# Scan stage of a convolution and Mamba block: the next block's first products of u and B ahead of the seventh step

**Trace summary.** One profiled execution on the slowest core, in us unless ns is written; L12 is line 12 of the kernel. 1 busy time (PEld: TensorE's weight loads), 2 busy tenths in 40 slices (PEclk: granted clock), 3 DMA queues, 4 the chain that ended last, 5 costly groups with the idle time before them and its releaser, 6 DMA issues.

```text
span 6110.9 us, 108145 instructions
## 1 busy us (share of the span) xinstructions
PE 5496.7 (90%) x30032; PEld 2150.9 (35%) x30032; DVE 4603.6 (75%) x6380; ACT 3617.4 (59%) x4214; POOL 4926.9 (81%) x2397
## 2 busy tenths in 40 slices
PE   7999998787799999788779999988878999997896
PEld 2222222455222222245522222234553222222554
DVE  6888882897688888288768888828876888882887
ACT  4676665444476767545447676754544766665454
POOL 4999994798499999488849999948984999994888
PEclk9999999898899999989889999998988999998898
DMA  3000000000300000000030000000002000000000
GB/s 70 0 0 0 0 0 1 1 0 0 70 0 0 0 0 0 1 1 0 1 70 0 0 0 0 0 1 1 0 10 60 0 0 0 0 0 1 1 0 14
DMA packets 34769, 46.75 MB, mean 8 GB/s; under 512 B 5664, under 2 KB 30368, under 8 KB 34464
## 3 DMA queue, kind: packets, MB, share of 16 engines
q1 hardware_dynamic: 34592, 44.47, 3.2%
HBM read 10.63 MB, written 8.39 MB: 3 GB/s over the span
## 4 chain that ended last, share of the span: by engine, by line
PE 68%; DVE 13%; issue 10%; ACT 4%; POOL 2%; DMA 1%; SPq 1%; DVEq 0%; ACTq 0%; POOLq 0%
PE ps L472 20%; PE ps L447 16%; PE ps L457 13%; DVE arena L1242 4%; PE ps L676 3%; PE ps L713 3%; DVE arena L1136 3%; DVE arena L1266 3%; PE ps L600 2%; PE ps L490 2%; ACT ps L1005 1%; DVE ps L1257 1%; PE ps L630 1%; PE ps L574 1%; PE ps L585 1%
## 5 line engine op out<-in xcount | busy, mean ns | idle before, releaser
L1136 DVE TENSOR_REDUCE arena<-ps 128x1 f32<-128x512 f32 x3840 | 2477.7, 686 | 543.0 <-PE ps L447 541.1
L903 ACT ACTIVATE arena<-ps 128x1024 f32<-128x1024 f32 x2048 | 2080.9, 1024 | 1080.8 <-PE ps L457 1046.0
L1374 POOL TENSOR_TENSOR arena<-arena 128x1024 f32<-128x1024 f32 x640 | 1509.2, 2358 | 312.9 <-ACT arena L903 210.6
L1378 POOL TENSOR_TENSOR arena<-arena 128x1024 f32<-128x1024 f32 x640 | 1550.2, 2422 | 50.1
L472 PE MATMUL ps<-arena 128*32 128x512 f32 x8192 | 1489.2, 605 | 38.6 <-POOL arena L1378 38.6
L475 PE MATMUL ps<-arena,cst 128*32 128x512 f32 x2816 | 1471.4, 605 | 0.0
L447 PE MATMUL ps<-arena 96*128 (+1 forms) x3840 | 1386.0, 384 | 24.0 <-DVEq L1155 21.4
L457 PE MATMUL ps<-arena 98*128 (+1 forms) x4096 | 1229.6, 382 | 8.9 <-ACT arena L903 5.1
L1416 POOL TENSOR_TENSOR arena<-arena 128x1024 f32<-128x1024 f32 x440 | 837.0, 1924 | 196.2 <-DVE ps L1257 191.2
L447 PEld LDWEIGHTS ps<-arena 96*128 (+1 forms) x3840 | 369.4, 96 | 1450.2 <-issue 587.0
L1005 ACT ACTIVATE ps<-ps 128x1024 f32<-128x1024 f32 x448 | 431.2, 1006 | 668.2 <-PE ps L676 667.9
(11 more groups left out here) (127 smaller groups left out, 4764.7 us busy)
## 6 DMA issues: line engine op xcount, KB each, us to landing
arena<-arena SPq DMA_DIRECT2D x192, 128.0 KB, 3.5
x<-x_in SPq DMA_DIRECT2D x16, 512.0 KB, 7.8
out<-arena SPq DMA_DIRECT2D x16, 512.0 KB, 7.1
arena<-arena SPq DMA_DIRECT2D x256, 1.0 KB
cst<-consts_in SPq DMA_DIRECT2D x1, 2000.5 KB, 8.3
arena<-raw_in SPq DMA_DIRECT2D x1, 192.0 KB, 8.3
```

Of the source, the lines that this page charges most:

```text
L903: nc.scalar.activation(p32[:, u % NB, :], src, ACT.Exp, scale=SCALE).then_inc(s_p32, 1)
L1136: nc.vector.tensor_reduce(mx[:, m:m + 1], ps[:, bank, :], AX.X, ALU.max).then_inc(s_red, 1)
L1374: nc.gpsimd.tensor_tensor(acc[:, g % ACCS, :], p32[:, u % NB, :], p32[:, (u + 1) % NB, :], ALU.add).then_inc(s_pair, 1)
L1378: nc.gpsimd.tensor_tensor(acc[:, g % ACCS, :], acc[:, g % ACCS, :], p32[:, (u + 2) % NB, :], ALU.add).then_inc(s_acc, 1)
```

**Timings so far.**

| | before |
|---|---|
| time, median of 3 runs | 6126.16 us (6111.8 to 6127.14) |
| the profiled execution | 6112.47 us, span 6110.9 us |
| TensorE matmul busy | 5496.7 us (90%) |
| VectorE busy | 4603.6 us (75%) |
| ScalarE busy | 3617.4 us (59%) |
| GpSimd busy | 4926.9 us (81%) |
| mean granted clock of TensorE | 0.944 |

**Task.**

```python
y = conv_general_dilated(x, conv_w, (1, 1), ((1, 1), (1, 1))) + conv_b
seq = y.reshape(B * H * W, TOKEN_NUM, GCN)            # 8 steps of 16 features
xz = einsum('nld,ed->nle', seq, in_proj_w)            # 32 + 32 channels
xi, z = split(xz, 2)
xc = silu(causal_conv1d(xi, conv1d_w) + conv1d_b)
dt, Bm, Cm = split(einsum('nld,ed->nle', xc, x_proj_w), [1, 1 + 16])
dt = softplus(einsum('nlr,dr->nld', dt, dt_proj_w) + dt_proj_b)
dA = exp(dt[..., None] * -exp(A_log))                 # 32 channels x 16 states
dBx = dt[..., None] * Bm[:, :, None, :] * xc[..., None]
def step(h, inp):
    a, b, c = inp
    h = a * h + b
    return h, sum(h * c[:, None, :], -1)
ym = (scan(step, 0, ...) + D * xc) * silu(z)
out = einsum('nld,ed->nle', ym, out_proj_w)
```

**Modification.** On TensorE, `b_columns` and `turn_u` of the next block move from behind the seventh `decay_rates` to ahead of it; to fit, `xi_half` moves ahead of the fourth, `c_columns` ahead of the sixth, one convolution tap ahead of the third, and the sums over states are cut at other places. On ScalarE the copies of u move ahead of the seventh `decays`. On VectorE the next block's products of step 0 move from behind the seventh `decayed` to ahead of it. No operation is added or removed.

```diff
@@ -781,48 +781,49 @@
                     other = 1 - par
                     decay_rates(S, par, 2)
                     if not last:
-                        conv(S + 1, 0, 6)
+                        conv(S + 1, 0, 7)
                     decay_rates(S, par, 3)
                     if not last:
-                        conv(S + 1, 6, 9)
+                        conv(S + 1, 7, 9)
                     if not first:
                         direct(S - 1, other, 1)
+                    if not last:
+                        turn(S + 1)
+                    if not first:
                         sum_4567(S - 1, other, 0, 1)
                     if not last:
-                        turn(S + 1)
+                        for n in range(2):
+                            xi_half(S + 1, n)
                     decay_rates(S, par, 4)
                     if not first:
-                        sum_4567(S - 1, other, 1, 2)
-                    if not last:
-                        for n in range(2):
-                            xi_half(S + 1, n)
+                        sum_4567(S - 1, other, 1, 5)
+                    if not last:
                         for n in range(2):
                             z_pair(S + 1, n)
-                    if not first:
-                        sum_4567(S - 1, other, 2, 3)
                     decay_rates(S, par, 5)
                     if not last:
                         for n in range(2):
                             dt_half(S + 1, other, n)
                     if not first:
-                        sum_4567(S - 1, other, 3, FOLDED)
+                        sum_4567(S - 1, other, 5, FOLDED)
+                    if not last:
+                        c_columns(S + 1, other)
                     decay_rates(S, par, 6)
-                    if not last:
-                        c_columns(S + 1, other)
                     if not first:
                         turn_y(S - 1, 0, not last)
                     direct(S, par, 0)
-                    sum_23(S, par, 0, 2)
-                    decay_rates(S, par, 7)
-                    if not last:
+                    sum_23(S, par, 0, 3)
+                    if not last:
+                        b_columns(S + 1, other)
                         for n in range(2):
                             turn_u(S + 1, n)
-                        b_columns(S + 1, other)
+                    decay_rates(S, par, 7)
+                    if not last:
                         decay_rates(S + 1, other, 1)
-                    sum_23(S, par, 2, 4)
+                    sum_23(S, par, 3, 5)
                     if not first:
                         turn_y(S - 1, 1, not last)
-                    sum_23(S, par, 4, FOLDED)
+                    sum_23(S, par, 5, FOLDED)
                     sum_1(S, par)
                     if not first:
                         out_project(S - 1, not last)
@@ -1043,9 +1044,9 @@
                         c_rows(S + 1, other)
                     if not first:
                         gated_rows(S - 1, 0)
+                    if not last:
+                        u_rows(S + 1, other)
                     decays(S, 7)
-                    if not last:
-                        u_rows(S + 1, other)
                     if not last:
                         decays(S + 1, 1)
                     if not first:
@@ -1305,12 +1306,13 @@
                             added(S, par, t)
                         if t < L - 2:
                             inputs(S, par, t + 1)
+                        elif t == L - 2 and not last:
+                            inputs(S + 1, other, 0)
                         if t == 1 and not first:
                             gate(S - 1, other, 0)
                         if t == 5 and not first:
                             gate(S - 1, other, 1)
                     if not last:
-                        inputs(S + 1, other, 0)
                         inputs(S + 1, other, 1)
                         dots(S + 1, other)
                 mblocks(dve, scan_block)
```

More of the change, by code:

```diff
@@ L783, in scan_block @@
                     if not last:
-                        conv(S + 1, 0, 6)
+                        conv(S + 1, 0, 7)
                     decay_rates(S, par, 3)
                     if not last:
-                        conv(S + 1, 6, 9)
+                        conv(S + 1, 7, 9)
                     if not first:
                         direct(S - 1, other, 1)
-                        sum_4567(S - 1, other, 0, 1)
                     if not last:
                         turn(S + 1)
-                    decay_rates(S, par, 4)
                     if not first:
-                        sum_4567(S - 1, other, 1, 2)
+                        sum_4567(S - 1, other, 0, 1)
                     if not last:
@@ L798, in scan_block @@
                             xi_half(S + 1, n)
+                    decay_rates(S, par, 4)
+                    if not first:
+                        sum_4567(S - 1, other, 1, 5)
+                    if not last:
                         for n in range(2):
                             z_pair(S + 1, n)
-                    if not first:
-                        sum_4567(S - 1, other, 2, 3)
                     decay_rates(S, par, 5)
@@ L807, in scan_block @@
                     if not first:
-                        sum_4567(S - 1, other, 3, FOLDED)
-                    decay_rates(S, par, 6)
+                        sum_4567(S - 1, other, 5, FOLDED)
                     if not last:
                         c_columns(S + 1, other)
+                    decay_rates(S, par, 6)
                     if not first:
@@ L814, in scan_block @@
                     direct(S, par, 0)
-                    sum_23(S, par, 0, 2)
+                    sum_23(S, par, 0, 3)
+                    if not last:
+                        b_columns(S + 1, other)
+                        for n in range(2):
+                            turn_u(S + 1, n)
                     decay_rates(S, par, 7)
                     if not last:
-                        for n in range(2):
-                            turn_u(S + 1, n)
-                        b_columns(S + 1, other)
                         decay_rates(S + 1, other, 1)
-                    sum_23(S, par, 2, 4)
+                    sum_23(S, par, 3, 5)
                     if not first:
                         turn_y(S - 1, 1, not last)
-                    sum_23(S, par, 4, FOLDED)
+                    sum_23(S, par, 5, FOLDED)
                     sum_1(S, par)
@@ L1045, in scan_block @@
                         gated_rows(S - 1, 0)
-                    decays(S, 7)
                     if not last:
                         u_rows(S + 1, other)
+                    decays(S, 7)
                     if not last:
```

**Estimate beforehand.** VectorE's recurrence was taken to set the scan's pace. Per block, 0.8 to 1.5 us won, plus 0.4, less 0.5, gave say 0.8; over 28 boundaries 22 us, so 6104 us, range 6078 to 6134.

**After the run.** Run time went down by 0.83%.

The changed kernel takes 6068.03 us (6067.95 to 6070.98, 4 runs), against 6119.25 us (6111.8 to 6127.14) for the kernel before, measured beside it: ratio 0.9917, 95% interval 0.99 to 0.9934. It is 51 us faster, more than twice the forecast of 22, and outside the range (6078 to 6134).

The account below looks back on a forecast made before the run.

Parts of the forecast that it names:

- step 7: Block boundary: next block's first products fill VectorE's 2.43 us wait for the last decays; 0.8 us won, nearer 1.5 at low clock.
- step 6: Finishing the sums of steps 4 to 7 sooner removes VectorE's 0.42 us wait before the products there.
- step 4: xi, 1.96 us, ahead of the fourth decay rates on TensorE starts them about 0.5 us late; VectorE has no slack.
- way to end slower: TensorE idles nearly 4 us before next block's first decay rates, clock falls, second step 2 us late; 6155 us; slower 0.14.

**Why the prediction was right in its direction and wrong in its size.**

**The cause.** The change fills VectorE's wait at the seventh step with useful work and closes TensorE's idle time there: VectorE's waits around that step went from 92.0 us (75.5 for the seventh decays, 16.5 for the next block's B and u) to 27.9 us over the 28 block boundaries (seven in each of four images), 64 us less. With the next block's first products put back behind the seventh multiplication on VectorE, and TensorE and ScalarE left in their new order, the waits were 86.7 us again and the kernel took 6093.34 us: half the gain was lost. With TensorE's idle time in the old order merely filled by a spare copy of B the kernel took 6096.38 us, 25 us less than before (16 us between the profiled executions), and the 16.5 us of waiting for B were gone: a part of the old wait was B and u made at 1.2 GHz. At the 24 boundaries that are not the first of an image every wait was then 2.43 us, 18 us less in sum than before. After the change TensorE made B, u and the seventh decay rates at a granted clock of 1.00 at every boundary. The two tests overlap and don't add up to a division of the 51 us.

**The step that failed: the size of step 7.** The prediction counted 9.2 us from the sixth addition to the dot products before, 8.4 after, 0.8 won, or 1.5 where the clock is low, and it added up 28 boundaries near the lower of the two. It took the 9.2 from one block, of 51.6 us, the shortest kind there is; the 28 blocks average 53.7 (1503.7 / 28) and go up to 55.6. Only 9 of the 28 boundaries took 9.2 us, at a granted clock of 1.00; at the other 19 the clock was 0.55 to 0.97 and the stretch took 10.2 to 11.1 us. So the waits at this place average 3.3 us before (92.0 / 28), not 2.43. After the change they average 1.0 (27.9 / 28), where 1.4 was said, and the overlap of consecutive pairs, 0.3 us, had been taken off the old sum and not off the new one: the timeline has 7.9 us (from 1176.80, where the sixth addition ends, to 1184.71), not 8.4, and 7.8 to 7.9 us at 24 of the boundaries, 7.0 to 7.4 at the first of each image. The win is 1.3 to 1.4 us where the clock had been full and 2.3 to 3.4 us elsewhere. So the term is 64.1 / 28 = 2.3 us a block in place of 0.8 to 1.5.

**Right: step 6.** 0.4 us a block was forecast for the products of step 6; the waits went from 9.6 us to 0, 0.34 a block (0.4 in every block but the first of an image, where there was none).

**Right in kind, too large: step 4.** xi ahead of the fourth decay rates was to cost 0.5 us; the waits there rose by 6.4 us, 0.23 a block.

**Right, and left out of the sum: what comes behind the seventh step.** The prediction named, as its way to end slower, that TensorE would idle nearly 4 us before the next block's first decay rates, that the clock would fall, and that the late sums would hold up the second step by 2 us. All of it happened, at half the size: idle 3.92 us, clock 0.50 in the 4.75 us behind it, waits of steps 1 and 2 from 13.2 to 39.5 us, 0.94 us a block. It belonged into the sum as a cost. That the clock does it was shown by filling that idle time with unused products: the waits fell to 10.1 us and the kernel to 6020.84 us. The low clock costs only where VectorE runs out of other work: with the next block's first products put back behind the seventh multiplication the idle time was 3.73 us and the first decay rates took 2.09 us too, yet the waits of steps 1 and 2 were 10.4 us.

The Trainium skill, page "TensorE: Matmul & The Clock Gate", Part 1, says that "the default state is throttled, and activity releases the throttle"; the runs agree: with the same useful work, in the same order, the mean granted clock of the execution was 0.951 and 0.963 with the filling.

**The sum, measured.** 64.1 at step 7 and 11.4 at step 6 (9.6 before its products, 1.8 before its multiplication), less 6.4 at step 4 and 26.3 at steps 1 and 2, is 42.8 us, of 44.4 between the profiled executions.

**The front moves.** The new order of convolution, xi, C and the sums alone, with the old order at step 7, brought nothing (6125.6 us, ratio 1.0008): what it won at steps 6 and 7 it lost at steps 3 and 4. The moves of B, u and the first products at step 7 alone brought 30 us (6090.95), and the front moves 23 more on top. Putting only C back behind the sixth decay rates, with the sum cut as before, cost 122 us (6190.07): it opened 2.27 us of idle time on TensorE ahead of those rates, in place of 0.55, and at 1.2 GHz behind it B and u were late by 4 us.

Left open: why the waits at the third step grow to 50 us with the front moves alone; and why the same idle time of 2.14 us before the seventh decay rates is followed by the low clock in some blocks of the kernel before and not in others. Neither was tried.

**What to carry to other kernels.**

Read several repeats of a loop before pricing one wait in it: here the block that was read was the shortest of its kind, one of 9 in 28 at full clock, and the average wait was a third longer. When work is moved into an engine's idle time, look where the idle time goes: on TensorE it came back here as a low clock elsewhere, and the work behind it then set the pace. Price the change with both ends, the wait that is filled and the queue of work that now starts later.

**What the runs showed of the hardware.**

Useless products made the kernel faster twice, by 25 us in the old order (16 between the profiled executions) and by 47 us in the new one, on an engine that was busy for 90% of the span. Idle times of only 2.27 us (with C put back) and 2.14 us (in some blocks before) were followed by matmuls at 1.2 GHz for several us. The same stretch of the kernel before, from the sixth addition to the dot products, took 9.2 us at a mean clock of 1.00 and 11.1 us at 0.55. With TensorE's idle time closed ahead of the seventh decay rates, the clock was 1.00 at all 28 boundaries while B, u and those rates were made. The kernel before also scattered more (6110.5 to 6129 us in 14 runs) than the changed one (6068 to 6071 in 4). In the profiled execution its blocks of 51.6 to 55.6 us came in different orders in the four images (373.7 to 379.6 us for seven blocks), while after the change each image took 364.5 to 365.0 us; that this is the cause of the scatter was not tested.
